# Reciprocal lengths by logarithm and exponential, a projection moved to the end of the stage before, and the last propagation's sum seeded in PSUM

### What does this kernel compute?

```python
x = _layernorm(x + _L0_gnn_ref(x, adj, L0_gnn_bias), axis=-1)
x = _layernorm(x + _L1_gnn_ref(x, adj, adj, L1_gnn_bias), axis=-1)
x = _layernorm(x + _L2_gnn_ref(x, adj, ...), axis=-1)
x = _layernorm(x + _L3_gnn_ref(x, adj, L3_gnn_bias), axis=-1)
```

```python
x_norm = xn / jnp.maximum(jnp.linalg.norm(xn, axis=-1, keepdims=True), 1e-12)
mean_sim = jnp.einsum('nbl,mbl->nm', x_norm, x_norm) / B
...
An = dinv[:, None] * A * dinv[None, :]
xw = jnp.einsum('nbl,lo->nbo', xn, weight)
out = jnp.einsum('sd,sbl->dbl', An, xw) + bias
```

### What does the change do?

Three parts:

1. `take_root` takes the logarithm and then the exponential of -0.5 times it, both on ACT, and writes the reciprocal root itself. DVE's reciprocal (`invert`) goes, in all four places (layer 0 and layer 3, early and late); `refine` stays. The root of the greatest length (`root_of_greatest`) is still a Sqrt.
2. Group 0's gravity projection leaves kernel_mix's first step and stands behind the pipeline of `propagate_and_mix_tokens`, in the same four banks, as soon as the language projection has been read out of each. PE's two waits at the head of kernel_mix go.
3. In `propagate`, ACT writes F_B times X plus the scaled bias into a PSUM bank (`seed`) ahead of the products, and the products accumulate onto it. There are four such banks instead of two, and four products after the degrees open them. ACT's `t` and POOL's add go; `bn_stats` and the final activation read the bank. A layer norm does not see the common factor F_B; its epsilon is scaled instead (`eps_f`, and POOL's first operation becomes a tensor_tensor). The statistics stand two steps earlier, the final activation too.

```diff
     def take_root(self, act):
         act.wait_ge(self.clamped, 1)
-        self.k.nc.scalar.activation(self.root, self.d, ACT.Sqrt).then_inc(self.root_r, 1)
-
-    def invert(self, dve):
-        dve.wait_ge(self.root_r, 1)
-        self.k.nc.vector.reciprocal(self.rn, self.root).then_inc(self.chain, 1)
+        self.k.nc.scalar.activation(self.root, self.d, ACT.Ln).then_inc(self.root_r, 1)
+        act.wait_ge(self.root_r, 1)
+        self.k.nc.scalar.activation(self.rn, self.root, ACT.Exp, scale=-0.5).then_inc(self.chain, 1)
...
                 pipeline(pe, B, depth, R, step)
+                for e in range(C):
+                    mix_head.project_gravity(pe, e, k.work[e])
...
-        px, po = k.work[0:2], k.work[2:4]
-        R, depth = 4, 7
+        px, po = k.work[0:2], [*k.work[2:4], *(k.ps(ctx, f"po{i}") for i in (2, 3))]
+        R, depth = 4, 5
...
+                def seed(b, q):
+                    if isinstance(b, int) and b < R:
+                        act.wait_ge(opened, b + 1)
+                        act.wait_ge(an_all, 3)
+                    else:
+                        settle(act, ln_r, b - R + 1, k.idle["act"])
+                    nc.scalar.activation(po[q][:], X[:, b, :], ACT.Identity, scale=k.s(F_B), bias=bias_f[:]).then_inc(seeded, 1)
...
+                    if second(s):
+                        adjacency_hi(range(0, C // 2))
+                        seed(0, 0)
+                        adjacency_hi(range(C // 2, C))
...
-                    if s.live(4):
-                        b, r = s.at(4), s.slot(4)
-                        act.wait_ge(o_d, b + 1)
-                        need(act, add_r, b - 1)
-                        nc.scalar.activation(t[:, r, :], po[r][:], ACT.Identity, scale=k.s(F_B), bias=bias[:]).then_inc(t_r, 1)
-                    if s.live(7):
-                        b, r = s.at(7), s.slot(7, 4)
+                    if s.live(2) and not second(s):
+                        seed(s.at(2), s.slot(2, R))
+                    if s.live(5):
+                        b, q = s.at(5), s.slot(5, R)
                         settle(act, nm_r, b + 1, k.idle["act"])
-                        nc.scalar.activation(X[:, b, :], X[:, b, :], ACT.Identity, scale=rstd[:, r, 0:1],
-                                             bias=rstd[:, r, 1:2]).then_inc(ln_r, 1)
+                        nc.scalar.activation(X[:, b, :], po[q][:], ACT.Identity, scale=rstd[:, q, 0:1],
+                                             bias=rstd[:, q, 1:2]).then_inc(ln_r, 1)
...
                     scaled_rows(0)
+                    nc.vector.tensor_scalar(k.s(F_B), k.s(TMP_A), k.s(SAN), None, ALU.mult).then_inc(an_all, 1)
                     scaled_rows(1)
+                    dve.wait_ge(an_all, 1)
+                    nc.vector.tensor_scalar(bias_f[:], bias[:], k.s(F_B), None, ALU.mult).then_inc(an_all, 1)
+                    nc.vector.tensor_scalar(eps_f[:], k.s(F_B), k.s(F_B), LN_EPS, ALU.mult, ALU.mult).then_inc(an_all, 1)
                     rest(0)
...
-                    if s.live(6):
-                        b, r = s.at(6), s.slot(6)
-                        settle(dve, add_r, b + 1, idle)
-                        nc.vector.bn_stats(bn[:, r, :], X[:, b, :]).then_inc(st_r, 1)
...
+                    if s.live(4):
+                        b, r, q = s.at(4), s.slot(4), s.slot(4, R)
+                        settle(dve, o_d, b + 1, idle)
+                        nc.vector.bn_stats(bn[:, r, :], po[q][:]).then_inc(st_r, 1)
...
-                    pool.tensor_scalar(rst[:, q, 1:2], mvt[:, q, 1:2], LN_EPS, None, ALU.add).then_inc(rsem, 1)
+                    pool.tensor_tensor(rst[:, q, 1:2], mvt[:, q, 1:2], eps_f[:], ALU.add).then_inc(rsem, 1)
...
-                        pool.tensor_tensor(X[:, b, :], X[:, b, :], t[:, r, :], ALU.add).then_inc(add_r, 1)
...
+                        for bank in po:
+                            nc.tensor.matmul(bank[:], wa_h[:], ahead.hi[:, 0, :], start=True, stop=False,
+                                             skip_group_check=True).then_inc(opened, 1)
                         ahead.subtract_more(pe, 0)
...
-                        need(pe, t_r, b - 1)
+                        pe.wait_ge(seeded, b + 1)
...
+    def project_gravity(self, pe, e, bank):
+        pe.wait_ge(self.tl_l, e + 1)
+        self.project(e, bank, "wg", self.tg_d)
...
-                pe.wait_ge(unit_ready, 2)
-                pe.wait_ge(msk_r, 2)
-
...
-                    sim.late.invert(dve)
                     sim.late.refine(dve)
...
-                        early.invert(dve)
                         add_outputs(s.at(1), work, range(0, 1))
                         early.refine(dve)
```

More of the change, by code:

```diff
@@ L1459, in step @@
                             pe.wait_ge(wl_r, b + 1 - H)
-                        need(pe, t_r, b - 1)
+                        pe.wait_ge(seeded, b + 1)
+                        q, ends = s.slot(3, R), isinstance(b, int) and b >= B - R
                         for c in range(C):
@@ L1464, in step @@
                             cs = slice(c * P, (c + 1) * P)
-                            nc.tensor.matmul(po[r][:], wh_b[:, cs], an_h[:, c, :], start=(c == 0), stop=False)
-                            nc.tensor.matmul(po[r][:], wh_b[:, cs], an_l[:, c, :], start=False, stop=False)
-                            last = nc.tensor.matmul(po[r][:], wl_b[:, cs], an_h[:, c, :], start=False, stop=(c == C - 1))
+                            nc.tensor.matmul(po[q][:], wh_b[:, cs], an_h[:, c, :], start=False, stop=False, skip_group_check=True)
+                            nc.tensor.matmul(po[q][:], wh_b[:, cs], an_l[:, c, :], start=False, stop=False, skip_group_check=True)
+                            last = nc.tensor.matmul(po[q][:], wl_b[:, cs], an_h[:, c, :], start=False,
+                                                    stop=(ends and c == C - 1), skip_group_check=True)
                         last.then_inc(o_d, 1)
@@ L1724, in kernel_mix @@
     DIAG, SMALL = 5, 15
-    tl_d, tl_h, tl_l = head.tl_d, head.tl_h, head.tl_l
-    (xs_hi, xs_lo, xt_in, tg_d, tg_h, tg_l, gl_d, gg_d, tl_c, tg_c, diag_r, bc_d, sum_r, mask_r, u_r, e_r,
+    tl_d, tl_h, tl_l, tg_d = head.tl_d, head.tl_h, head.tl_l, head.tg_d
+    (xs_hi, xs_lo, xt_in, tg_h, tg_l, gl_d, gg_d, tl_c, tg_c, diag_r, bc_d, sum_r, mask_r, u_r, e_r,
      k_r, kt_in, kt_h, kt_l, v_d, v_h, v_l, o_d, o_u, bn_r, mv_r, rs_r, nm_r, ln_r, sq_r, sq_h, sq_l, ns_d, ksm, msk_r, consts,
@@ L1920, in step @@
                         project(s.at(0), s.slot(0), w["wl_h"], w["wl_l"], None, tl_d)
-                    if s.live(0):
+                    if s.live(0) and not begun(s):
                         project(s.at(0), s.slot(0), w["wg_h"], w["wg_l"], tl_l, tg_d)
```

52 lines of the change are left out of this document (23 added, 29 removed).

### What did one profiled run look like?

How to read it: one execution, slowest core, us unless ns; L and a number is a source line. 1 busy time by engine, 2 the same in 40 slices (tenths; PEclk the granted TensorE clock), 3 DMA queues, 4 the chain that set the end, 5 groups by cost and what they waited for, 6 DMA issues and landing times. The chain is left out here.

```text
span 1373.7 us, 28978 instructions
## 1 busy us (share of the span) xinstructions
PE 1300.4 (95%) x8828; PEld 722.6 (53%) x8828; DVE 1067.2 (78%) x2156; ACT 806.1 (59%) x1342; POOL 562.8 (41%) x862
## 2 busy tenths in 40 slices
PE   6899979999999989999999999999988897999997
PEld 2356545555555445555555555555544466455553
DVE  0698788888888848888888888888999877366664
ACT  4734536777777734555555555555535536478786
POOL 3200116777778811222222222222221010788887
PEclk9999989999999999999999999999999997999999
DMA  8867100200000022222222222222234420122222
GB/s 320 286 200 243 66 1 1 31 0 0 0 0 0 1 32 39 39 39 40 39 38 38 38 38 38 38 43 42 39 126 149 137 92 1 62 93 77 84 76 99
DMA packets 122911, 93.68 MB, mean 68 GB/s; under 512 B 87648, under 2 KB 87776, under 8 KB 122848
## 3 DMA queue, kind: packets, MB, share of 16 engines
q1 hardware_dynamic: 122720, 92.76, 23.7%
q0 software_dynamic: 128, 0.13, 0.0%
HBM read 54.86 MB, written 17.04 MB: 52 GB/s over the span
## 5 line engine op out<-in xcount | busy, mean ns | idle before, releaser
L2312 POOL TENSOR_TENSOR sq_lo<-sq,sq_hi 128x512 f16<-128x512 f32 x56 | 64.8, 1157 | 130.9 <-ACT sq_hi L1960 130.9
L482 PE MATMUL work<-tg_l,tg_h 128*128 128x512 f16 x256 | 88.9, 383 | 12.3 <-ACT tg_h L474 6.4
L1209 PE MATMUL work<-an_h,xwh 128*128 128x512 f16 x256 | 97.7, 382 | 2.3 <-DVE an_l L1092 2.3
L1211 PE MATMUL work<-an_h,xwl 128*128 128x512 f16 x256 | 97.8, 382 | 0.0
L1210 PE MATMUL work<-an_l,xwh 128*128 128x512 f16 x256 | 97.6, 381 | 0.0
L1942 PE MATMUL work<-m_h,xT 128*128 128x512 f16 x256 | 97.0, 379 | 0.0
L1943 PE MATMUL work<-m_l,xT 128*128 128x512 f16 x256 | 97.0, 379 | 0.0
L1944 PE MATMUL work<-m_h,xT 128*128 128x512 f16 x256 | 97.0, 379 | 0.0
L482 PE MATMUL work<-unit_lo,unit_hi 128*128 128x512 f16 x256 | 88.6, 384 | 7.1 <-ACT unit_hi L474 6.7
L2354 POOL TENSOR_TENSOR rnl<-rnl,scalars 128x4 f32<-128x4 f32 x16 | 16.6, 1035 | 170.6 <-DVE rnl L2279 170.6
L1163 POOL TENSOR_TENSOR x_all<-x_all,t 128x512 f32 (+1 forms) x64 | 81.2, 1269 | 11.8 <-ACT t L1045 6.2
(11 more groups left out here) (479 smaller groups left out, 4391.9 us busy)
## 6 DMA issues: line engine op xcount, KB each, us to landing
x_all<-in_x_dram SPq DMA_DIRECT2D x16, 1024.0 KB, 14.4
tl<-rn_rows SPq DMA_DIRECT2D x64, 256.0 KB, 3.8
xT<-rn_rows SPq DMA_DIRECT2D x64, 256.0 KB, 3.7
out_dram<-x_all SPq DMA_DIRECT2D x64, 256.0 KB, 2.0
weights_a<-in_L_gnn_W_lang_dram SPq DMA_DIRECT2D x1, 1024.0 KB, 12.0
weights_a<-in_L_gnn_W_O_dram SPq DMA_DIRECT2D x4, 256.0 KB, 4.8
weights_b<-in_L_gnn_W_grav_dram SPq DMA_DIRECT2D x1, 1024.0 KB, 8.0
an_h<-in_L_gnn_W_V_dram SPq DMA_DIRECT2D x1, 512.0 KB, 6.0
```

The costliest lines, as they stand in the source:

```text
L482: nc.tensor.matmul(pair[i][:], stat, lo[:, r, :], start=first, stop=False, skip_group_check=True)
L1209: nc.tensor.matmul(po[r][:], wh[:, r, cs], an_h[:, c, :], start=(c == 0), stop=False)
L1211: last = nc.tensor.matmul(po[r][:], wl[:, r, cs], an_h[:, c, :], start=False, stop=(c == C - 1))
```

### What were the times without the change?

| | us |
|---|---|
| median of 3 runs | 1378.71 (1377.47 to 1379.06) |
| profiled execution | 1375.41 |
| its span, first to last instruction | 1373.7 |
| PE busy in the span | 1300.4 |
| DVE, ACT, POOL busy | 1067.2, 806.1, 562.8 |

### What was expected?

PE was taken to bound the kernel, so only its idle gaps were worth time. The terms summed to -13.2 us from the profiled 1375.41, giving 1362.2, and with 3.3 added a median of 1365.5 us; range 1361.0 to 1371.0.

### Faster or slower?

Change in run time: -1.0%.

The changed kernel takes **1364.86 us**, median of four runs (1363.1 to 1365.87), beside 1378.88 for the kernel before on the same chip (1377.47 to 1379.81): ratio 0.9898, interval 0.9881 to 0.9915. Forecast were 1365.5 and a range of 1361 to 1371. Measured a second time, the same kernel came to 1364.88 beside 1376.66, ratio 0.9914 (0.9900 to 0.9927), so that the gain is 14.0 us in the first measurement and 11.8 in the second.

A forecast was written before the change was run, and what follows sets the result against it.

The forecast's parts named there:

- Lengths, the price: Each logarithm and exponential pair takes two table loads, 3.8 us of ACT, nothing of DVE, no drain.
- The rival of one load for both functions: Logarithm and exponential share one table load: layer 0 -5.1, layer 3 early about 0; sum -15.6, 1363.1 us, chance 0.14.
- Layer 0, early: In layer 0's early half the store comes 0.3 us earlier; ends 0 and 1.5.
- Layer 0, late: Layer 0's grams: the 2.49 gap before the third group goes, PE continues at full clock: -3.5 us.
- Layer 3, early: ACT's second load and exponential delay the last group's tg_h, with 0.74 of slack: +0.8 us.
- Layer 3, late: Layer 3's grams: the 4.31 gap shrinks to 0.96 and the clock stays up: -4.5 us.
- The projection: At the head of kernel_mix the gravity gram starts at 491.5 instead of 496.79: -5.2 us.
- Seeds, start: Last propagation's start: opening products and seed delay PE's first product, clock low before and after: +1.4 us.
- Seeds, steady: Last propagation's tiles cost nothing: DVE's chain to xl takes 2.2 of 3.2 us, leaving 1.0 cover.
- the slower rival: DVE's chain bn_stats to xl exceeds 3.2 us, PE waits each last-propagation tile: at 3.5 costs 18, 1383.5 us, chance 0.05.
- Seeds, end: Behind PE's last product t and POOL's add go, while POOL's first operation takes 0.56: -2.2 us.
- The clock rival: Low clock also behind layer 3's 0.96 gap (+1.2) and new waits at kernel_mix's head (+2.6): -9.4, 1369.3, chance 0.23.

The follow-up runs named there:

- e10: The changed kernel with e9's three moves, and one Abs_reciprocal_sqrt activation in place of logarithm and exponential: 1363.98 us, ratio 0.9908.
- after_again: The changed kernel measured again, unchanged, beside the kernel before: 1364.88 us, ratio 0.9914.
- e1: The changed kernel with Sqrt on ACT and DVE's reciprocal put back in all four places: 1369.73 us, ratio 0.9953.
- the first trace: The first profiled execution of the changed kernel itself, nothing further changed: 1365.35 us, span 1363.6.
- e9: The changed kernel with layer 0's early store earlier on POOL, layer 3's early root behind ACT's last tg_h, opening products before the degrees wait: 1363.38 us.
- all five traces: Five profiles of kernels that keep the new lengths and layer 0's loads; layer 0's grams take 96.26 to 98.59 us in them.
- e3: The changed kernel with the last propagation as before (two banks, t on ACT, POOL's add, no opening products): 1365.87 us, ratio 0.9928.
- e2: The changed kernel with group 0's gravity projection and its two waits back at the head of kernel_mix: 1370.44 us, ratio 0.9958.
- e13: e9 with the opening products behind the last subtraction instead, and eleven unread products ahead of layer 3's closing grams: 1359.49 us, ratio 0.9883.

### Why was the prediction right or wrong?

- **The bound and the sign.** Right. PE was busy nearly throughout, time came from its gaps, and the kernel gets longer when the lengths or the projection alone are undone (4.9 and 5.6 us by medians, 5.4 and 6.1 by the ratios). For the seeds (1.0 and 1.9) the intervals overlap; there the gain rests on the rows, 2.9 at the end against 1.4 at the start.
- **Lengths, the price.** Right: two loads to a pair, 3.9 us of ACT where 3.8 was said, no drain. The rival of one load for both functions did not hold, and e10, which has one load by another function, shows no gain from it once the chain is off ACT's path to `tg_h`.
- **Layer 0, early.** Between nothing and the 0.3 said. In after_again the store stands at 47.23, in e1 at 47.60; in the first trace it stands 0.9 later than in the earlier trace rows, behind a square that waits 4.89 for PE, as the prediction suspected of POOL's own square. e9 shows that the place in POOL's queue held it, and that the stage keeps nothing of an earlier store.
- **Layer 0, late.** The gap fell as said and the fourth group came 2.98 earlier (83.96 to 80.98). The step that failed is "so PE goes on without a gap" as the end of the account: PE waits 1.15 to 1.27 for DVE before the fourth group in all five traces, and later, in four of them, for units that wait for broadcast rows. Of -3.5 the stage kept -2.9 in the first trace, where the rows make PE wait for nothing, and -1.5 in the mean over five traces against e1. In that mean the gaps are as long as in e1, 4.3 and 4.24, and what is kept is the time that the lower clock behind the gap of 2.49 had cost, which the prediction did not list. I followed the wait that went to the next one on DVE, and did not look at what feeds DVE. Whether the weights' loads ahead of the rows or the rows' own scatter makes them late stays open: with the loads moved the stage is not shorter than that mean.
- **Layer 3, early.** Right in size and mechanism: +0.83 by the trace, +0.7 against e1, with `tg_l` as releaser. e9 takes it back by moving the root.
- **Layer 3, late.** The gap became 0.91 where 0.96 was said, at full clock. The term -4.5 was mis-sized at about -3.5 (against e1), since the next group then waits for its own broadcast row, 2.09 in the first trace, 0.85 in after_again, nothing in e3, whose stage is the shortest that way (106.54). Why the rows land so differently was not tried. Against the profile of before only -0.65 shows; without the 1.67 of the clock at the head and the new gap of 2.09 it would be -4.4.
- **The projection.** Right: -5.45, forecast -5.2. PE's gaps came as 0.93 and 1.56 for 1.2 and 1.6, and the clock stayed up behind both. e2, with the projection back, has the old gap and the lower clock again.
- **Seeds, start.** Right: the way from the stage's first product to the first spread grew from 7.83 to 9.26, +1.43. The opening products make 0.88 of it: e13, where they stand in another place, takes 8.38. "The clock behind the gap is low before and after" did not hold in the first trace: 0.58 from 1166.79 to 1170.00 before, 1.00 from 1160.17 to 1164.00 after. In after_again it did (0.50). The -0.5 in the table's row behind the first spread comes from there.
- **Seeds, steady.** The cost, nothing, was right (3.26 a tile with and without), and the slower rival did not come. The step "cover is this 1.0 us on DVE" was wrong: I ended DVE's chain at `xl` and left out `xwl` behind it, on which the same projection waits through its bank. The chain is 1254.13 - 1251.32 = 2.8 long, not 2.2, and 0.33 was left. The chance of 0.05 for that rival was too low for a margin of that size.
- **Seeds, end.** Mis-sized: -2.9 instead of -2.2 (3.17 from the end of PE's last product to the final activation's end, with 0.38 for the product, where the earlier trace rows give 6.09). POOL's first operation, which I priced at the 0.56 of another tensor_tensor, took 0.19.
- **The clock rival.** It did not hold where it was placed: behind 0.91, 0.93 and 1.56 us the clock stayed up. It showed at the head of layer 3's grams instead, a gap that I had not listed, and there with the old lengths as well. Only the profile of before was spared it, of ten traces with an idle gap of 3.5 us or more there; no run says why, and it is 1.67 us of the 3.1 that the sum lacks. With the new gap of 2.09 in the same grams that is more than the 3.1; the other rows of the table give 0.7 of it back.

### What carries over to other kernels?

Follow a removed wait through two hands, not one: past the engine that waited to the queue that feeds it, because a stage that runs nearly at PE's rate finds its next limit within a microsecond or two. When you state the cover of a new wait, walk the engine's queue to its end and ask of each operation which PE instruction waits for it, through a ring of banks too. A product that only opens a bank belongs where PE already waits, and a gap that lowers the clock can be filled with products that nobody reads, which here kept the clock up, though by itself it did not part the medians. Read the granted clock in windows and not off the first product behind a gap: here it fell 0.6 us later.

### What was not expected of the hardware?

POOL's small tensor_tensor (128x1) has a wide spread: line 1410 took 190 ns at least and 733 in the median of its 64 uses. The trace parts them cleanly: in the 18 uses beside which DVE runs no `xl` it takes 0.19 (two of these run beside `xwl`, which reads PSUM), in the 46 beside `xl`, which reads two SBUF tiles, 0.54 to 0.75.

```profile
L1410 POOL TENSOR_TENSOR rstd<-mv,eps_scaled x64: 190/733/750, 1164.8 to 1358.9; 128x1 f32<-128x1 f32 x64
```

That `xl` is the cause was not tried by a change of DVE's work. And the granted clock is not a function of the gap's length alone: behind 2.07 us the products ran at the lower level at 1028.56 of the first trace, behind 2.08 at 1029.31 of after_again they did not, and behind 3.70 in the profile of before they did not either.
